# Attention row maxima: two key chunks taken from a product with key sums and a product with key differences

**Trace summary.** How to read it: one execution, slowest core, us unless ns; L and a number is a source line. 1 busy time by engine, 2 the same in 40 slices (tenths; PEclk the granted TensorE clock), 3 DMA queues, 4 the chain that set the end, 5 groups by cost and what they waited for, 6 DMA issues and landing times.

```text
span 2500.2 us, 37244 instructions
## 1 busy us (share of the span) xinstructions
PE 2379.8 (95%) x13046; PEld 1362.0 (54%) x13046; DVE 1968.0 (79%) x3834; ACT 1230.6 (49%) x1507; POOL 297.9 (12%) x338
## 2 busy tenths in 40 slices
PE   5788999999999999999999999999999999999999
PEld 5547888888887777833333333333333333333335
DVE  6786765555557667499999999999999999999974
ACT  3631111111111111166777777777777777777773
POOL 1276740000000000000000000000000430440000
PEclk9898999999999999999999999999999999999999
DMA  7038895544554444201101101101230440441002
GB/s 268 30 133 313 306 252 176 172 171 169 174 175 141 172 149 149 81 6 26 21 7 26 26 2 26 26 10 17 34 86 1 61 51 10 60 60 22 6 2 68
DMA packets 136553, 230.49 MB, mean 92 GB/s; under 512 B 22464, under 2 KB 105312, under 8 KB 133216
## 3 DMA queue, kind: packets, MB, share of 16 engines
q1 hardware_dynamic: 115856, 190.52, 26.2%
q0 software_dynamic: 18176, 36.75, 6.2%
q10 hardware_dynamic: 2384, 1.40, 0.2%
HBM read 178.22 MB, written 49.88 MB: 91 GB/s over the span
## 4 chain that ended last, share of the span: by engine, by line
PE 77%; DVE 16%; issue 3%; POOL 2%; DMA 1%; ACT 0%; DVEq 0%; ACTq 0%; SPq 0%; POOLq 0%
PE bank L919 19%; PE bank L1033 19%; PE sc L955 16%; DVE r L1359 14%; PE bank L968 11%; PE bank L955 5%; PE sc L1018 2%; PE sc L833 1%; POOL slot_rows L529 1%; POOL slot_rows L535 1%; PE sc L913 1%; PE bank L1007 1%; PE sc L1086 1%; DMA r<-in_L_attn_x_dram 1%; PE bank L828 0%
## 5 line engine op out<-in xcount | busy, mean ns | idle before, releaser
L1359 DVE TENSOR_REDUCE r<-bank 128x1 f32<-128x512 f32 x2006 | 1252.0, 682 | 94.4 <-PE bank L919 90.9
L764 ACT ACTIVATE r<-sc 128x1024 f32<-128x1024 f32 x1024 | 992.3, 1021 | 405.7 <-PE sc L1018 403.9
L919 PE MATMUL bank<-turned 48*128 48x512 f32 x2006 | 714.0, 472 | 47.1 <-DVE r L1359 14.7
L919 PEld LDWEIGHTS bank<-turned 48*128 48x128 f32 x2006 | 284.2, 183 | 729.5 <-DVE r L1359 636.9
L1033 PE MATMUL bank<-r 128*17 128x512 f32 x4096 | 539.1, 598 | 0.1
L1018 PE MATMUL sc<-turned 50*128 50x512 f32 x2048 | 460.7, 403 | 2.2 <-ACT r L764 0.9
L741 ACT ACTIVATE r<-r 128x512 f32<-128x512 f32 x156 | 98.3, 630 | 697.7 <-DVE r L1320 697.7
L955 PE MATMUL sc<-r 128*128 128x256 f32 x1872 | 434.1, 383 | 2.9 <-ACT r L730 1.5
L955 PEld LDWEIGHTS sc<-r 128*128 128x128 f32 x1872 | 353.2, 191 | 61.7 <-issue 11.9
L1018 PEld LDWEIGHTS sc<-turned 50*128 50x128 f32 x2048 | 275.3, 185 | 22.5 <-ACT r L764 10.1
L968 PE MATMUL bank<-r 128*128 128x256 f32 x1248 | 277.4, 381 | 0.0
(11 more groups left out here) (165 smaller groups left out, 1167.9 us busy)
## 6 DMA issues: line engine op xcount, KB each, us to landing
r<-in_L_ffn_W_dram SPq DMA_DIRECT2D x78, 1024.0 KB, 6.8
r<-in_L_ffn_Wo_dram SPq DMA_DIRECT2D x39, 1024.0 KB, 5.4
turned<-qk_parts SPq DMA_DIRECT2D x168, 128.0 KB
slot_rows<-qk SPq DMA_DIRECT2D x13, 771.0 KB, 16.7
r<-slot_rows SPq DMA_DIRECT2D x39, 256.0 KB, 5.5
slot_out<-r SPq DMA_DIRECT2D x39, 256.0 KB, 2.2
qk_parts<-r POOLq DMA_DIRECT2D x32, 256.0 KB, 5.5
qk_parts<-qk POOLq DMA_DIRECT2D x32, 256.0 KB, 5.5
```

The source lines that it names most:

```text
L764: nc.scalar.activation(pexp[kt % 2][s], sc[s], ACT.Exp).then_inc(s_exp, 1)
L919: mm(dst, qT[p][r * HR:r * HR + SROWS, q0:q0 + P], kT[p][r * HR:r * HR + SROWS, k * 512:(k + 1) * 512], start=True, stop=True).then_inc(s_ ...
L1359: V.tensor_reduce(mx[:, r, t, k:k + 1], bank[held], AX_X, ALU.max).then_inc(s_mr, 1)
```

**Old kernel.**

| | before |
|---|---|
| median of 3 runs | 2500.36 us |
| the profiled execution | 2502.14 us, span 2500.2 us |
| TensorE (PE) busy | 2379.8 us, 95% |
| VectorE (DVE) busy | 1968.0 us, 79% |
| ScalarE (ACT) busy | 1230.6 us, 49% |
| GpSimd (POOL) busy | 297.9 us, 12% |

**Computes.**

```python
# x: (2, 2048, 256) f32, 16 heads of 16
q, k = rope(q, k)
scores = einsum('bhqd,bhkd->bhqk', q, k)      # no scaling
probs  = softmax(scores, axis=-1)             # subtracts the row maximum over the 2048 keys
out    = einsum('bhqk,bhkd->bhqd', probs, v)
x      = x + out @ w_out.T + mixture_of_experts(layernorm(x))
```

**Change tried.** For two chunks A and B of 512 keys, max(q·A, q·B) = 0.5 (q·(A+B) + |q·(A−B)|). Before the attention GpSimd forms the sums and differences of the first two key chunks and writes their high and low parts to HBM; each pair loads them beside its keys. Of the four maximum products of a slot one is now with the differences ("D"), one with the sums ("S", a slot later than its D), and two with the plain chunks 2 and 3. ScalarE copies the absolute value of D to SBUF after its two exponentials, and VectorE takes S plus this copy and the maximum in one instruction (tensor_tensor_reduce), so that it has three instructions in a slot instead of four. LEAD goes from 5 to 6, the ring's order is listed over all heads, and the maxima of two halves are kept apart.

```diff
-LEAD = 5
+LEAD = 6
+ROW_AT = 12
...
-def maxima_of(qh, kt):
-    return (qh + 1, 4 * (LEAD + kt)) if kt < ST - LEAD else (qh + 2, 4 * (kt - ST + LEAD))
+def maxima_of(m, slot):
+    g = ST + LEAD + 2 * ST * m + slot
+    n, t, b = g // ST, g % ST // 2, g % 2
+    uses = [(n, t, b, "D"), (n, t, 0, "S") if b else (n, t - 1, 1, "S") if t else (n - 1, HT - 1, 1, "S"),
+            (n, t, 0, 2 + b), (n, t, 1, 2 + b)]
+    return [u if u[0] < NBH and (m or slot or u[3] != "S") else None for u in uses]
+def ring_order():
+    for m in range(NPAIR):
+        for slot in range(2 * ST):
+            n, kt = 2 * m + slot // ST, slot % ST
+            first, second, third, fourth = maxima_of(m, slot)
+            row = ("R", n + 1) if kt == ROW_AT and n + 1 < NBH else None
+            out = ("O", n - 1) if kt == 1 and n > 0 else None
+            yield from (u for u in (first, row, second, out, third, fourth) if u)
+BANK, BEFORE, PRODUCTS, READS, COPIES = {}, {}, {}, {}, {}
+for place, use in enumerate(ring_order()):
+    BANK[use] = RING[place % 3]
+    BEFORE[use] = [u for u in BANK if BANK[u] == BANK[use]][-2:-1]
+    if use[0] not in ("R", "O"):
+        PRODUCTS[use] = MAXMM + 4 * LEAD + len(PRODUCTS) + 1
+        (COPIES if use[3] == "D" else READS)[use] = len(COPIES) + 1 if use[3] == "D" else MAXMM + 4 * LEAD + len(READS) + 1
...
+    size, n = cut(r3, 2 * TC, 2, TC)
+    junk, n = cut(r3, n, TC)
     qT = [turned[:, i, :] for i in range(2)]
     kT = [turned[:, 2 + i, :] for i in range(2)]
...
+    def load_pair_keys(eng, m, p, done):
+        for r in range(B):
+            for j, part in enumerate((0, 1, 0)):
+                row = r * HR + j * HD
+                eng.dma_start(pair_keys[p].bitcast(F32)[row:row + HD, :], pair_parts[part, ds(m * HD, HD), r, :]
+                              ).then_inc(done, 16)
...
                 load_pair(sp, m + 1, 1 - p, s_kq)
+                load_pair_keys(sp, m + 1, 1 - p, s_kq)
...
+        def split_pair(k):
+            r, n, i = k // 4, 2 + k // 2 % 2, k % 2
+            if k > 0:
+                pool.wait_ge(s_pls, 16 * k)
+                pool.wait_ge(s_phs, 16 * k)
+            nc.gpsimd.tensor_tensor(high[1], qk[:, n, r * S:r * S + TC], qk[:, n, r * S + TC:r * S + 2 * TC],
+                                    (ALU.add, ALU.subtract)[i]).then_inc(s_ps, 1)
+            pool.wait_ge(s_ps, k + 1)
+            nc.gpsimd.tensor_copy(high[0].bitcast(F32R), high[1]).then_inc(s_ph, 1)
+            pool.wait_ge(s_ph, k + 1)
+            rows = [pair_parts[part].rearrange("(p e) r t -> e p r t", e=2)[n - 2][:, r, i * TC:(i + 1) * TC]
+                    for part in range(2)]
+            pool.dma_start(rows[0], high[0]).then_inc(s_phs, 16)
+            nc.gpsimd.tensor_tensor(high[1].bitcast(F32R), high[1], high[0], ALU.subtract).then_inc(s_pl, 1)
+            pool.wait_ge(s_pl, k + 1)
+            pool.dma_start(rows[1], high[1]).then_inc(s_pls, 16)
         pool.wait_ge(s_hT, 1)
+        pool.wait_ge(s_rope, 2 * NC)
+        for k in range(8):
+            split_pair(k)
+        pool.wait_ge(s_pls, 16 * 8)
+        pool.wait_ge(s_phs, 16 * 8)
         for k in range(4 * NC):
             split(k)
...
         for p in range(2):
             ones_rows(p, 2 * p)
             load_pair(pool, p, p, s_kq0)
-            pool.wait_ge(s_kq0, 16 * LOADS * (p + 1))
+            if p == 0:
+                load_pair_keys(pool, 0, 0, s_kq0)
+                pool.wait_ge(s_kq0, 16 * LOADS)
...
         stage(0, 0)
         pool.wait_ge(s_vb, B)
         stage(1, 1)
+        pool.wait_ge(s_yo, NBLK)
+        load_pair_keys(pool, 1, 1, s_kq0)
...
+        reads_of = {c: READS[u[:3] + ("S",)] for u, c in COPIES.items()}
+        def copy_size(use):
+            c = COPIES[use]
+            act.wait_ge(s_mm, PRODUCTS[use])
+            if c > 2:
+                act.wait_ge(s_mr, reads_of[c - 2])
+            nc.scalar.activation(size[:, c % 2], bank[BANK[use]], ACT.Abs).then_inc(s_cp, 1)
...
                 for kt in range(ST):
                     probs(n, kt, 0)
                     probs(n, kt, 1)
+                    use = maxima_of(m, ST * qh + kt)[0]
+                    if use:
+                        copy_size(use)
                     if kt == 0 and not (first and qh == 0):
                         copy_out(n - 1)
...
+        def take(use):
+            for before in BEFORE[use]:
+                if before[0] == "R":
+                    pe.wait_ge(s_rc, before[1] + 1)
+                elif before[0] == "O":
+                    pe.wait_ge(s_on, before[1] + 1)
+                elif before[3] == "D":
+                    pe.wait_ge(s_cp, COPIES[before])
+                else:
+                    pe.wait_ge(s_mr, READS[before])
+            return bank[BANK[use]]
+        def maximum(use):
+            if use == (2, 0, 0, "D"):
+                pe.wait_ge(s_kq0, 16 * LOADS * 2)
+            elif use[0] % 2 == 0 and use[1:] == (0, 0, "D"):
+                pe.wait_ge(s_kq, 16 * LOADS * (use[0] // 2 - 1))
+            dst = take(use)
+            n, t, r, keys = use
+            p = n // 2 % 2
+            rows = slice(r * HR, r * HR + SROWS)
+            q0 = n % 2 * HALF + t * P
+            k = (pair_keys[p][rows, 0:TC] if keys == "S" else pair_keys[p][rows, TC:2 * TC] if keys == "D"
+                 else kT[p][rows, keys * TC:(keys + 1) * TC])
+            mm(dst, qT[p][rows, q0:q0 + P], k, start=True, stop=True).then_inc(s_mm, 1)
...
                 for kt in range(ST):
-                    half, e0 = maxima_of(qh, kt)
-                    more = half < 2 or not last
+                    n = 2 * m + qh
+                    uses = maxima_of(m, ST * qh + kt)
                     nxt = (m, p, qh, kt + 1) if kt < ST - 1 else (m, p, 1, 0) if qh == 0 else (m + 1, 1 - p, 0, 0)
                     ahead = kt < ST - 1 or qh == 0 or not last
-                    if more:
-                        maximum(half, e0)
-                    if kt == ST - LEAD + 1 and (qh == 0 or not last):
-                        turn_rows(2 * m + qh + 1, take("R", qh + 1))
-                    if more:
-                        maximum(half, e0 + 1)
-                    if kt == 1 and not (first and qh == 0):
-                        turn_out(2 * m + qh - 1, take("O", qh - 1))
+                    if uses[0]:
+                        maximum(uses[0])
+                    if kt == ROW_AT and n + 1 < NBH:
+                        turn_rows(n + 1, take(("R", n + 1)))
+                    if uses[1]:
+                        maximum(uses[1])
+                    if kt == 1 and n > 0:
+                        turn_out(n - 1, take(("O", n - 1)))
                     if ahead:
                         scores(*nxt, 0)
-                    if more:
-                        maximum(half, e0 + 2)
+                    if uses[2]:
+                        maximum(uses[2])
                     if ahead:
                         scores(*nxt, 1)
-                    if more:
-                        maximum(half, e0 + 3)
+                    if uses[3]:
+                        maximum(uses[3])
                     values(m, p, qh, kt)
                     if qh == 1:
                         beside(kt)
...
-            V.tensor_reduce(mx[:, r, t, k:k + 1], bank[held], AX_X, ALU.max).then_inc(s_mr, 1)
+            V.tensor_reduce(mx[:, n, r, t, k:k + 1], bank[held], AX_X, ALU.max).then_inc(s_mr, 1)
...
-            dve.wait_ge(s_mr, MAXMM * (n + 1))
-            if not isinstance(n, int) or n > 0:
+            dve.wait_ge(s_mr, READS[n, HT - 1, 1, "S"] if n > 0 else MAXMM)
+            if n > 0:
                 dve.wait_ge(s_rt, n)
-            V.tensor_reduce(mneg, mx, AX_X, ALU.max, negate=True).then_inc(s_mch, 1)
+            V.tensor_reduce(mneg, mx[:, n % 2, :, :, int(n > 1):4], AX_X, ALU.max, negate=True).then_inc(s_mch, 1)
...
+                if n + e == 0:
+                    V.memset(mx[:, 1], -3.0e38).then_inc(s_mi, 1)
+                    dve.wait_ge(s_mi, 1)
                 if n > 0 and e == 0:
                     minus_maxima(0)
...
-        def pair(m, first=False, last=False):
-            places = ring_places(first, last)
-            for qh in range(2):
-                for kt in range(ST):
-                    half, e0 = maxima_of(qh, kt)
-                    more = half < 2 or not last
-                    if kt == ST - LEAD and (qh == 0 or not last):
-                        minus_maxima(2 * m + qh + 1)
-                    for e in range(e0, e0 + 4):
-                        if e == e0 + 1 and kt == ST - LEAD + 1 and (qh == 0 or not last):
-                            copy_rows(2 * m + qh + 1, places["R", qh + 1, 0][0])
-                        if more:
-                            max_read(2 * m + half, e, places["M", half, e][0])
-                        if e == e0 + 1 and kt == 1 and not (first and qh == 0):
-                            head_out(m, qh - 1, places["O", qh - 1, 0][0])
```

(54 more changed lines are left out.)

**Forecast.** The prediction took an attention slot as bound by a chain in which TensorE alternates with the first product's reader. From 2.76 to 2.63 us over 512 slots gains 66 us, less 6 us: 2440 us, range 2412 to 2478 us.

**After the run.** Faster: a run takes 2.6% less time than it did.

The changed kernel takes 2436.49 us (median of 4 runs, 2434.62 to 2438.45) against 2501.32 us before (4 runs): a ratio of 0.9738, 95% interval 0.9722 to 0.9755, or 64.8 us less. The profiled execution took 2436.09 us, its span is 2434.2 us.

The account below looks back on a forecast made before the run.

Parts of the forecast that it names:

- The chain of a slot: Attention slot: value products, first product, its reader and fourth product in turn; 2.69 us becomes 0.98 + 0.48 + 0.59 + 0.04 + 0.50 = 2.59 us.
- The reader's price: Attention slot: ScalarE's read of D costs what a copy of a bank of the same size costs, 0.59 us.
- VectorE off the path: Attention slot: VectorE falls to three reads of about 0.69 us, 2.07 us, sum with the sizes included, and leaves the path.
- VectorE's load in the other slots: Attention slots with transpositions: these cost less than before, as VectorE has room; average slot 2.76 us before, 2.63 us after.
- ScalarE near its limit: Attention slot: exponentials of 1.94 us and the 0.59 us read make 2.53 us, nearly using up ScalarE's idle 0.75 us.
- the copy of the head output: One slot of 16: another 0.59 us makes ScalarE need 3.12 us, some 0.5 us over the turn, 0.03 us per slot.
- the transpositions: Two per half in the attention, also using the ring: cost less than before, within the 2.63 us taken per slot.
- The number of slots: Attention: 0.13 us less per slot, counted over 512 slots, gives 66 us.
- 6 us for four more products ahead and for semaphore delays: Ahead of the attention and on a fuller ScalarE: 6 us taken off the gain.
- GpSimd's work on sums and differences: Early in the kernel: the extra work lies beside expert blocks that don't wait for it.
- The way to a slower kernel: Attention: ScalarE waits for D, then for scores that wait for it; 3.28 us per slot, about 2770 us; slower, chance 0.06.

**Why the prediction was right, and where it missed.**

The forecast was 2440 us in a range of 2412 to 2478 us; measured are 2436.49 us. The main cause of the gain is that the PSUM bank which the fourth maximum product of a slot waits for is now freed by ScalarE, which reads the product with the differences (D) in 0.60 us, instead of by VectorE, which read the first plain product in 0.69 us. This takes 0.10 us from every regular slot, 2.69 to 2.59 us; regular are about 13 of the 16 slots of a half, and the others have a transposition or a copy besides. The second cause is that VectorE, with three reads in a slot instead of four, lengthens these others less.

- **The chain of a slot.** The prediction took the slot as a ring of value products, first product, its reader and fourth product, and said 2.69 us would become 2.59 us. The slots measure 2.69 and 2.59 us. With VectorE given back its fourth read, but ScalarE left as the reader of the first product, regular slots stayed at 2.59 us and the kernel took 2456.41 us, 44 us less than before. With the two products exchanged, so that VectorE reads the first one and all work is as after the change, they went to 2.70 us and the kernel to 2498.36 us.
- **The reader's price.** The estimate for it was the 0.59 us of a copy of a bank in the trace before; the absolute value takes 0.60 us. From 1190 to 1700 us ScalarE ran 593 instructions, which are 388 exponentials, 193 absolute values and 12 copies, and its waits for products explain 33.5 of its 33.8 idle us. The Trainium skill, "ScalarE: Activation LUTs", section "Table sets: the hidden batching unit", says that cheap functions such as abs come along in every table set. The trace agrees: it has 5 table loads of 1.28 us, as the trace before has, one of them at the exponentials and none at the absolute values, although the two functions alternate.
- **VectorE off the path.** This was said rightly for regular slots, also that its new instruction would cost about a plain read: 692 ns against 683 ns. The Trainium skill, "VectorE: DVE Perf Modes", section "Why PSUM operands drop a tier", holds every float32 operation with a PSUM operand at one element per cycle. The two nearly equal times agree with that but don't show that PSUM is the reason, as a plain maximum over a float32 copy in SBUF took 0.69 us too (in the kernel with four reads).
- **VectorE's load in the other slots.** The three longest slots of a half took 1.22 us over three regular ones before and 0.72 us after, and 1.25 us with four reads and the new reader. With only 16 columns of the second product read in the kernel before, it was 0.49 us; regular slots stayed at 2.69 us, and the kernel took 2483.42 us. So of the 65 us some 44 go to the new reader and, once it is there, some 20 to the lighter VectorE (2456.41 to 2436.49 us). The split depends on the order of the steps: with VectorE still the first product's reader, its lighter load gained 17 us in the kernel before with the short second read, and 2.5 us in the changed kernel with the products exchanged, where one slot in 16 took 3.33 us.
- **ScalarE near its limit.** The prediction summed 2.53 us of work into a turn of 2.59 us and forecast no stall, which held: it still waits 0.17 us for D in a regular slot, 0.11 us more than this sum leaves, as the first exponential starts 0.10 us before the read of D ends (1115.38 and 1115.48 us). With 512 columns less of exponentials per slot the time is the same, 2436.40 us.
- **A term too large: the copy of the head output.** It was priced at some 0.5 us in one slot of 16, as overrun of ScalarE. The slot grew by 0.15 us (2.74 us), and just as much with the shorter exponentials, so it isn't the overrun. What the times and the program's own wait point to is this: the copy runs right behind the read of D and ends at 1105.13 us, and the next value products, which wait for it because they write the same bank, load weights at 1105.24 us.

```profile
1104.55 0.58 ACT L802 COPY r<-bank 128x512 f32<-128x512 f32 x1
...
1105.24 0.16 PEld L1108 LDWEIGHTS bank<-r 128*17 128x17 f32 x8 [0.35 <-issue]
```

- **A term too small: the transpositions.** The prediction left them 0.01 us per slot over the regular 2.59 us (2.63 less the 0.03 us of the copy). The two slots with one take 2.91 and 2.84 us, 0.57 us over two regular ones, or 0.036 us per slot. The copy's true price is 0.01 us per slot, so the two errors nearly cancel, which is luck: 2.63 us is also the measured average (1343.8 us over 511 slots).
- **The number of slots.** The 0.13 us were taken for all 512 slots, 66 us. The last 22 have no maximum products and take 55 us in both kernels, and from the first value product to the last the kernel gained 63.4 us.
- **A term that didn't show: 6 us for four more products ahead and for semaphore delays.** The first value product came at 1065.8 us before and at 1063.2 us after. In the three experiments on the changed kernel it came at 1064.5, 1070.0 and 1064.1 us, and in the one on the kernel before at 1062.6 us. The four products are lost in this scatter, and so is GpSimd's work on sums and differences (341 us busy instead of 298 us), as the prediction had said. A regular slot shows no added delay either. Without the 6 us the forecast would have been 2434 us.
- **The way to a slower kernel** was that ScalarE couldn't fill its idle time and a slot would grow to 3.28 us. It needed the scores to wait for D; they don't. The two exponentials run from 1115.38 to 1117.31 us, and the next D, started at 1116.94 us, can be read only about 0.5 us later, so they fit in between.

Not settled by a run is what sets the slot once this wait is shorter still, since none shortened the read of D itself. The starts of TensorE's products give an estimate. Those ahead of the fourth maximum product start 0.23 to 0.24 us apart (1114.69, 1114.93, 1115.16 us), and the fourth starts 0.38 us behind the last of them, at 1115.54 us (0.37 us in the median of 168 slots from 1190 to 1700 us), so TensorE still loses about 0.14 us of the 2.59 us there. In the kernel before the same place had 0.47 us (1601.72 to 1602.19 us), about 0.23 us lost of 2.69 us. Both give, as an estimate, about 2.46 us for a slot in which this wait is gone. The last product ahead of the fourth in the kernel after, and in the kernel before:

```profile
1115.16 0.40 PE L1093 MATMUL sc<-turned 50*128 50x512 f32 x1
```

```profile
1601.72 0.40 PE L1018 MATMUL sc<-turned 50*128 50x512 f32 x1
```

**What to carry to other kernels.**

In a ring of few PSUM banks ask which single read frees the bank that the last product of a turn needs, and give that read to the engine that can begin at once and ends soonest. Here that was 0.10 us of each regular slot, while 0.4 to 0.5 us less of work in a slot, on VectorE or on ScalarE, moved no regular slot. A slot with a fixed chain and a few slots with extra work are two accounts: here a shorter read in the chain paid in the regular slots, less work for the reader only in the long ones. Exchanging the order of two products, with all work kept, is a cheap test of such a chain.

**What the runs showed of the hardware beyond that.**

- The chain of waits can pass over the wait that sets the pace. In this slot of the kernel after it names only TensorE, though the fourth maximum product waits for ScalarE (its weights load at 1115.53 us, 0.05 us after the read of D ends):

```profile
1114.41 0.44 PE bank L1077 x2
1114.85 0.24 PE sc L1093 x2
1115.09 0.23 PE bank L1077
1115.32 0.24 PE sc L1093
1115.56 0.47 PE bank L1077
```

  The ends of matmuls are modelled, and here the modelled end of the scores, 1115.56 us, lies just behind the end of ScalarE's read, 1115.48 us, so the chain takes the scores for what held the fourth product up. The waits of the weight loads show it, from 1190 to 1700 us (total us, times, longest):

```profile
PEld bank L1077 <- DVE small L1509: 148.9, 175, 0.9
...
PEld bank L1077 <- ACT r L817: 72.3, 180, 0.4
```

  The first row is no stall, since the value products run in that time. The second says that in 180 of 193 slots the weights of the fourth product could be loaded only when ScalarE was done.
- TensorE's busy share rose from 95% to 97% with the same matmuls in less time; neither number tells how near its limit it is.
- A second operand from SBUF and a float32 result of 512 columns cost VectorE 9 ns over a plain maximum (692 against 683 ns). The read of its accumulator takes 83 ns, but it ends only 0.01 us behind the instruction itself (1115.62 against 1115.61 us), and it delayed the bank's release by 0.02 us where VectorE read the first product.
